# Two groups of a first expert mixture computed as chosen-expert tiles, their keys made in the steps of the attention that follows, and three swaps of order in the causal steps

### What is the reference?

```python
def mixture(x):                                   # applied twice, before and behind the focus
    xf = x.reshape(-1, H)                         # 4096 tokens, H = 128
    logits = xf @ Wr + br                         # 8 experts
    topk_w, topk_idx = top_k(logits, 2)           # only two experts of a token have a weight
    topk_w = softmax(topk_w)
    gate = sum(one_hot(topk_idx, 8) * topk_w[..., None], axis=1)
    h = relu(einsum('th,ehf->etf', xf, W1) + b1)  # 256 hidden channels for each expert
    y = einsum('etf,efh->eth', h, W2) + b2
    return einsum('te,eth->th', gate, y)

def focus(x):                                     # 16 heads of 8, at most 3 rounds
    q, k, v = ln(x) @ Wq, ln(x) @ Wk, ln(x) @ Wv  # k and v are made once
    for i in range(3):
        out = softmax(ln(q @ lq) @ ln(k @ lk).T) @ (v @ lv)
        q = q + out                               # unless converged
    return out @ Wo
```

### Which lines change?

In the first mixture groups 0 to 5 stay dense. Groups 6 and 7 become chunk 0 of chosen-expert tiles: ranked beside dense groups 0 to 2, run behind dense group 2, gathered back and added beside dense group 4. The second mixture keeps its two chunks (now 1 and 2). The keys of groups 0 to 3 are made in the mixture wholly, those of group 4 with their last part in the focus, and those of groups 5, 6 and 7 in steps 0 to 4, 4 to 8 and 8 to 12 of the first focus round. For this the whole first round is written out, and so are the dense groups of the first mixture. Buffers that both mixtures use for their chunks come in two places. In the causal steps VectorE takes the sums of head group 0 before the ffn's mixed inputs, TensorE takes the value products of head group 1 before the attention's output transposes, and ScalarE takes one evacuation and one layer norm's deviations earlier.

```diff
-NC = (NG - AHEAD) // 2
-ND = NG + AHEAD + 1
+FIRST = NG - 2
+ND = FIRST + AHEAD + 1
+CHUNKS = ((0,), (1, 2))
+NC = 3
+KEYS_LATE = FIRST - 2
...
-        LEAD = 5
+        LEAD = 13
...
-            with eng.Fori(0, (B - 3 - lead) // 2) as i:
-                one(i * 2 + lead, 1, i + lead // 2)
-                one(i * 2 + lead + 1, 0, i + lead // 2 + 1)
+            if it:
+                with eng.Fori(0, (B - 3 - lead) // 2) as i:
+                    one(i * 2 + lead, 1, i + lead // 2)
+                    one(i * 2 + lead + 1, 0, i + lead // 2 + 1)
...
+        def late_keys(it, b):
+            if it or not isinstance(b, int):
+                return []
+            return [(g, b - 4 * i) for i, g in enumerate(range(KEYS_LATE + 1, NG)) if 0 <= b - 4 * i <= 4]
...
+            # GpSimd
+            send(0, 0, CT // 2)
+            key_parts(0)
+            send(0, CT // 2, CT)
+            key_parts(1)
+            for w in range(CT // 2):
+                fetch(0, w)
+            for g in range(2, KEYS_LATE):
                 key_parts(g)
...
             # ScalarE, causal step
                 causal_exps(n, 4)
+                evacuate_group(n, 1)
                 if before:
                     causal_out(n - 1)
-                evacuate_group(n, 1)
                 causal_exps(n, 5)
...
+                if within(n, 0, B - 5):
+                    token_norm(norm1(n + 4), mv, lnv, rstd)
                 causal_exps(n, 7)
                 if ahead:
                     causal_values(n + 2)
                 value_sums(n)
-                if within(n, 0, B - 5):
-                    token_norm(norm1(n + 4), mv, lnv, rstd)
...
             # TensorE, causal step
                     elif hp == 4:
+                        causal_values(n, p, 1)
                         if before:
                             causal_out(b)
-                        causal_values(n, p, 1)
...
             # TensorE, focus step (VectorE, ScalarE alike)
                         for hp in range(HP):
                             pair_scores(n, p, half, hp)
-                            if (step, hp) == (2, 1):
-                                key_queries(NG - 1)
-                            if (step, hp) == (3, 1):
-                                key_values(NG - 1)
+                            for g, step in late:
+                                if (step, hp) == (2, 1):
+                                    key_queries(g)
+                                if (step, hp) == (3, 1):
+                                    key_values(g)
...
             # TensorE, order of the stages
-            mixture_groups(pe, lambda g, u: mixture(g, u, 0, True))
-            any_path(pe, fast_focus, general_focus)
...
+            for g in range(AHEAD):
+                mixture(g, g % 2, 0, True, more=lambda g, e: ahead(0, g, e))
             pe.wait_ge(sem("tile_in_0"), 16)
+            tiles(0)
+            for g in range(AHEAD, FIRST - 1):
+                mixture(g, g % 2, 0, True, more=lambda g, e: ahead(0, g, e))
+            any_path(pe, fast_focus, general_focus)
             for g in range(AHEAD):
-                mixture(g, g % 2, NG, False, more=ahead)
...
+                mixture(g, g % 2, FIRST, False, more=lambda g, e: ahead(1, g, e))
+            tiles(1)
+            mixture(AHEAD, AHEAD % 2, FIRST, False, more=lambda g, e: ahead(1, g, e))
...
             # VectorE, causal step
+                if before:
+                    causal_sums(b, 0)
                 if first:
                     mix_inputs(mix1(n + 3))
-                if before:
-                    causal_sums(b, 0)
                 row_maxima(n, 2)
```

More of the change, by code:

```diff
@@ L75, in macaron_kernel, with part, order_in @@
         made = {}
+        def part(c):
+            return min(c, 1)
+        def order_in(c):
+            return max(c - 1, 0)
         def sem(name):
@@ L246, in macaron_kernel @@
[L246 to L256, removed]
+        small = [free[2][:, 2048:4096], free[2][:, 0:2048]]
+        chunk_home = [(small[part(c)], order_in(c)) for c in range(NC)]
@@ L257, in macaron_kernel @@
+        slot_i = [[b[:, 1544 + 16 * i:1560 + 16 * i].bitcast(I32).rearrange("p (k t) -> p k t", k=2) for i in range(3)]
+                  for b in small]
         ahead_b = k_const[:, 0:P]
@@ L398, in macaron_kernel @@
[L398 to L403, removed]
+        def last_group(body, *more):
+            body(FIRST - 1, (FIRST - 1) % 2, *more)
@@ L584, in body @@
                         ahead = follow(n, b, 2)
-                        late = it == 0 and isinstance(b, int) and b == LEAD - 1
-                        if late:
-                            key_parts(NG - 1, late_parts)
+                        late = [g for g, step in late_keys(it, b) if step == 4]
+                        for g in late:
+                            key_parts(g, late_parts)
+                            if g == NG - 1:
+                                sp.wait_ge(sem("K_out"), (g + 2) * 48 * GB)
                         if ahead:
                             fast_operands(*ahead, p, half + 1)
-                        if late:
-                            sp.wait_ge(sem("K_out"), (NG + 1) * 48 * GB)
+                        for g in late:
+                            if g < NG - 1:
+                                sp.wait_ge(sem("K_out"), (g + 2) * 48 * GB)
                     fast_steps(sp, it, body)
             def general_focus():
-                key_parts(NG - 2)
-                key_parts(NG - 1)
+                for g in range(KEYS_LATE, NG):
+                    key_parts(g)
                 sp.wait_ge(sem("K_out"), (NG + 1) * 48 * GB)
@@ L687, in _ @@
             load_quad(0, 1)
+            for q in range(QUADS):
+                if q + 2 < QUADS:
+                    load_quad(0, q + 2)
+                store_quad(0, q)
+                if q == 1:
+                    key_parts(1)
+            for g in range(2, KEYS_LATE):
+                key_parts(g)
+            any_path(sp, fast_focus, general_focus)
+            biases(1)
+            results(0)
+            results(1)
+            first, second = CHUNKS[1]
+            sent(first)
+            load_quad(first, 0)
+            load_quad(first, 1)
             results(2)
-            for c in range(NC):
+            for c in CHUNKS[1]:
                 for q in range(QUADS):
@@ L1010, in _ @@
             any_path(pool, fast_focus, general_focus)
[L1012 to L1038, removed]
+            for c in CHUNKS[1]:
+                send(c, 0, CT)
+            for c in CHUNKS[1]:
                 for w in range(CT // 2):
@@ L1295, in mixture @@
                 m = base + g
-                front = g < AHEAD if more else not isinstance(g, int) or g < NG - 1
-                before = keys and not (isinstance(g, int) and g == 0)
+                front = g < (AHEAD if base else FIRST - 1)
+                before = keys and g > 0
                 hidden(m, 0)
@@ L1359, in fast_focus @@
             def fast_focus():
-                last_group(lambda g, u: mixture(g, u, 0, True, True))
+                last_group(lambda g, u: mixture(g, u, 0, True, True, more=lambda g, e: ahead(0, g, e)))
                 for it in range(MAX_ITER):
@@ L1541, in _ @@
-            for c in range(NC):
-                for i in range(SLOTS):
-                    if i == 0:
-                        act.wait_ge(sem("D_slots"), c * 2 + 1)
-                    tile_relu(c, i)
-                    if i % QT == 1 and i // QT + 1 < QUADS:
-                        quad_rows(c, i // QT + 1)
-                    if i == SLOTS - 3 and c + 1 < NC:
-                        quad_rows(c + 1, 0)
-            mixture(AHEAD, AHEAD % 2, NG, False, more=ahead)
+                    mix_logits(a + 1)
@@ new lines, in tiles @@
+            def tiles(k):
+                for c in CHUNKS[k]:
+                    for i in range(SLOTS):
+                        if i == 0:
+                            act.wait_ge(sem("D_slots"), c * 2 + 1)
+                        tile_relu(c, i)
+                        if i % QT == 1 and i // QT + 1 < QUADS:
+                            quad_rows(c, i // QT + 1)
+                        if i == SLOTS - 3 and c + 1 in CHUNKS[k]:
+                            quad_rows(c + 1, 0)
+            for g in range(AHEAD):
+                mixture(g, g % 2, 0, True, more=lambda g, e: ahead(0, g, e))
@@ L1966, in mixture @@
                 m = base + g
-                front = g < AHEAD if more else not isinstance(g, int) or g < NG - 1
-                before = keys and not (isinstance(g, int) and g == 0)
-                start = isinstance(g, int) and g == 0
+                front = g < (AHEAD if base else FIRST - 1)
+                before = keys and g > 0
+                start = g == 0
                 hidden(m, u, 0)
@@ L2196, in general_focus @@
             def general_focus():
-                last_group(lambda g, u: mixture(g, u, 0, True))
-                key_tokens(NG - 1)
```

(152 more changed lines are left out.)

603 lines of the change are left out of this document (301 added, 302 removed).

### What did one profiled run look like?

The page is one execution under the profiler, slowest core; times in us unless marked ns, Lnnn a source line. Parts: engine busy times, 40 slices in busy tenths (PEclk is TensorE's granted clock), DMA queues, the critical chain, the costliest instruction groups (busy, mean ns, idle before and its releaser), DMA issues. The chain is left out here.

```text
span 1534.8 us, 37569 instructions
## 1 busy us (share of the span) xinstructions
PE 1361.5 (89%) x11749; PEld 946.6 (62%) x11749; DVE 1013.5 (66%) x3281; ACT 869.0 (57%) x1595; POOL 499.0 (33%) x786
## 2 busy tenths in 40 slices
PE   4788888889859999999889999999889999899998
PEld 3566666666637777777555555555555555567876
DVE  3688888887736767676655665666666666676534
ACT  3566766766524434343657776777666667343543
POOL 5355556565320000001323333232322222003433
PEclk9799999999859999999999998999999999999999
DMA  5232231322120000000435553545444444001232
GB/s 147 73 84 56 69 82 46 77 70 59 39 64 22 11 12 10 11 10 15 123 98 137 128 130 95 135 114 134 114 110 108 108 113 104 3 8 49 93 105 76
DMA packets 75213, 116.69 MB, mean 76 GB/s; under 512 B 9401, under 2 KB 60753, under 8 KB 65876
## 3 DMA queue, kind: packets, MB, share of 16 engines
q1 hardware_dynamic: 73044, 111.05, 28.0%
q0 software_dynamic: 2048, 4.20, 0.9%
HBM read 85.72 MB, written 29.37 MB: 75 GB/s over the span
## 5 line engine op out<-in xcount | busy, mean ns | idle before, releaser
L1356 ACT ACTIVATE e_buf<-ps_q 128x1024 f32<-128x1024 f32 x192 | 196.5, 1023 | 100.8 <-PE ps_q L2068 100.5
L2079 PE MATMUL ps_o<-e_buf,v_st 128*32 128x256 f32 x3072 | 210.7, 393 | 4.6 <-POOL v_st L938 4.2
L1356 ACT ACTIVATE e_buf<-ps_k 128x1024 f32<-128x1024 f32 x192 | 195.6, 1019 | 18.1 <-PE ps_k L2068 16.1
L1931 PEld LDWEIGHTS ps_o<-w,e_buf 128*128 128x128 f32 x1536 | 185.0, 195 | 15.3 <-issue 13.9
L1931 PE MATMUL ps_o<-w,e_buf 128*128 128x128 f32 x1536 | 192.5, 280 | 0.0
L3023 DVE COPY o_sb<-ps_o 128x256 f32<-128x256 f32 x192 | 80.9, 422 | 109.7 <-PE ps_o L2079 65.1
L2497 DVE TENSOR_REDUCE mx<-ps_q 128x3 f32<-128x384 f32 x256 | 130.1, 547 | 34.0 <-PE ps_q L1635 34.0
L1173 ACT ACTIVATE e_buf<-ps_k 128x768 f32<-128x768 f32 x128 | 103.1, 806 | 57.9 <-PE ps_k L1646 56.4
L2068 PE MATMUL ps_q<-q_st,k_st 73*128 73x256 bf16 x768 | 119.8, 280 | 16.0 <-DMA q_st<-scr_q 15.1
L2079 PEld LDWEIGHTS ps_o<-e_buf,v_st 128*32 128x32 f32 x3072 | 81.4, 110 | 75.8 <-issue 34.6
L2068 PEld LDWEIGHTS ps_q<-q_st,k_st 73*128 73x128 bf16 x768 | 60.5, 98 | 102.4 <-issue 69.5
(11 more groups left out here) (397 smaller groups left out, 2931.5 us busy)
## 6 DMA issues: line engine op xcount, KB each, us to landing
q_st<-scr_q SPq DMA_DIRECT2D x64, 576.0 KB
k_st<-scr_k SPq DMA_DIRECT2D x192, 192.0 KB
scr_q<-parts SPq DMA_DIRECT2D x64, 192.0 KB, 2.1
scr_k<-parts SPq DMA_DIRECT2D x84, 64.0 KB
slots_in<-heads_out SPq DMA_DIRECT2D x2, 1536.0 KB
slots_out<-heads_out SPq DMA_DIRECT2D x12, 256.0 KB, 2.1
heads_out<-slots_in SPq DMA_DIRECT2D x10, 256.0 KB, 3.2
out_dram<-x SPq DMA_DIRECT2D x8, 256.0 KB
```

Source lines behind the costliest of these rows:

```text
L1356: act.activation(e_buf[g % 2][:, hp * 2 % HG:hp * 2 % HG + 2, :], (ps_q, ps_k)[hp % 2][:, :, :], ACT.Exp).then_inc(sem("fast_exp"), 1)
L1931: last = mm(ps_o[:, e % 2, t * P:(t + 1) * P], h_sb[e % 2][:, f, t * P:(t + 1) * P], w2[:, e * NF + f, :], start=f == 0, stop=f == NF - 1)
L2079: last = mm(ps_o[VW * j:VW * j + VW, g % 2, 0:T], v_st[p][:, kt, HG * g + j, :], e_buf[g % 2][:, j, kt * T:(kt + 1) * T], start=kt == 0, s ...
```

### How long did it take before?

| | |
|---|---|
| median of three runs | 1533.3 us |
| profiled execution: own time, span | 1536.57 us, 1534.8 us |
| PE (TensorE matmuls) busy | 1361.5 us (89%) |
| DVE (VectorE) busy | 1013.5 us (66%) |
| ACT (ScalarE) busy | 869.0 us (57%) |
| POOL (GpSimd) busy | 499.0 us (33%) |
| mean granted TensorE clock | 0.955 of full speed |

### What was predicted before the run?

The prediction took TensorE to bound the first mixture and the focus; 1533 us, less 31 in the mixture, plus 15 in the focus, nothing for the causal swaps, gave 1517 us, with a range of 1502 to 1531 us.

### Faster or slower?

New time over old: 0.9835, so faster.

The changed kernel takes 1511.05 us (median of four runs, 1510.04 to 1512.24); the ratio to the kernel before is 0.9835, with a 95% interval of 0.9808 to 0.9862. By the medians about 22 us are gone, by the ratio 25.

What follows compares the result with a forecast made beforehand.

Steps and rivals of the forecast that it cites:

- the chunk shortens the first mixture: First mixture: two dense groups (70 us) leave, 23 tiles (32 us) and 7 us of extras come; about 31 us shorter.
- what the keys of two groups cost in the focus: Focus: 9 us of TensorE work for two groups' keys, plus 3 us of waits each; 15 us longer.
- I give the two new groups 3 us each: Focus: waits on the keys' chain through VectorE, ScalarE and GpSimd, put at 3 us for each added late group.
- the first 72 us: Start of the focus before the change, holding its one late group: TensorE idle 12 us where 3 would be usual.
- the swaps in the causal steps count as nothing: Causal steps: the swaps move latencies of no saturated engine, so they were counted as no change in time.

### Why was the prediction right or wrong?

The time came within the range that was forecast, 1511 us where 1517 were named, and faster as forecast. The reasons given for it were mostly wrong: two errors of about 20 us cancelled, so the close hit was luck.

**Right: the chunk shortens the first mixture.** Two dense groups at 35 us each were to leave and 23 tiles with their ends, 39 us, to come, a gain of 31 us. The mixture fell from 289.0 to 252.8 us, 36 us. All tiles' output products lie in a stretch of under 40 us. The mechanism held, with the gain mis-sized by 5 us. Some 2 us of these are in the working: 980 records at 128 a group are 7.66 groups, and 275 us for them make 35.9 us a group, not 35.

**Wrong in size: what the keys of two groups cost in the focus.** The forecast was 15 us, made of 9 us of TensorE work for the two groups and 3 us of waits for each, with most of the idle time in the first focus steps before the change laid to the focus starting up. The first round grew from 188 to 224 us. The step that failed is "I give the two new groups 3 us each". A late group, one whose keys are made in the focus, spreads them over five steps, 0 to 4; steps 2 and 3 of it took 16.4 and 17.3 us, where steps without keys take about 10.6. Its steps 0 to 3 took 57.9 us together, 15.5 us more than four without keys. The keys' own work was sized about right (4.4 us of busy TensorE, where 4.5 were forecast), so waits and clock took about 11 us a group and not 3.

The focus does not only start slowly; the keys' chain was the slow thing in the first 72 us that the forecast read. TensorE stood 1.7 us in each of steps 2 and 3 because VectorE read the products out of their PSUM bank behind work for a later batch, and the same two waits of 1.7 us stand in the trace of the kernel before. A fall of TensorE's clock to 1.2 GHz stood in step 3, where the mean granted clock was 0.70. With VectorE reading the products first, and nothing else changed, the round took 205.8 us and the kernel 1492.9 us (0.9698 of the time before). So 6 us of the cost of each of the three late groups were these waits and falls. The other 5 us of waits and clock a group remain; with the reads moved the clock fell in step 1 (0.88), beside a wait of 1.7 us that no run took away. Writing the steps out was not tried without the keys; step 12, written out and with only a last key part in it, took 10.2 us, as steps in the loop before did.

**Wrong: that the swaps in the causal steps count as nothing.** The forecast said that they "move latencies of no saturated engine". This is the main cause of the measured outcome: with the three swaps alone, without the chunk and the late keys, the kernel ran at 0.9869 of the time before, 20 us; with the chunk, the late keys and the written-out steps alone it ran at 0.9978, 3 us and hardly to be told from none. Most of the swaps' gain is one of them: with VectorE taking the sums before the ffn's mixed inputs, alone, the ratio was 0.9874 (0.9838 to 0.9909), 19 us. By the ratios it is nearly all, by the profiled executions two thirds: the causal stage became 15.9 us shorter with this swap and 24.0 us with all three, and a causal step in the middle of the stage took 22.6 us, where it had taken 23.9 before and took 21.8 with all three. No engine is saturated there (PE is busy about 20.6 of 23.9 us in a step), but VectorE took its instructions in the order in which the kernel lists them, and TensorE waited once a step for a read that stood on VectorE behind 1.3 us of other work.

That wait was 0.88 us, and the ten steps that were compared became 1.26 us shorter with this swap alone. Steps at full clock became 0.8 us shorter, about the wait. The rest is TensorE's clock: seven of ten steps before held a fall to half speed and were 1.3 us longer for it; with this swap three did, and with the whole change none. Four falls fewer are 0.5 us a step. All seven falls began inside the wait or within 0.6 us behind it. That they went because the waits went is inferred from this; no run changed the clock by itself.

**What was not foreseen at all: which wait counts.** The longest wait in the causal steps, 1.2 us before the transposes of the attention's output, was taken away alone by taking the value products first. It fell from 12.1 to 0.2 us in the stretch, and the steps took 24.0 us where they had taken 23.9; half of it stood again before other instructions. The Trainium skill, page "Perfetto Trace Analysis", section "Optimization Strategy", advises to find the gaps on the engine in question, see what each waits for, and make that come sooner. The trace agrees for the gap of 0.88 us, where VectorE's read was made to come sooner. The larger gap of 1.2 us was closed in another way, with other TensorE work put in front of it, and that won nothing: here a gap's length did not tell what its removal was worth.

**Open.** The last 0.2 to 0.5 us of a step came with the deviations' swap beside the other two; it was not run alone. The second mixture's 2.9 us have no cause shown. With the causal swaps alone, which do not touch that stage, it was as much shorter (222.6 us against 225.6), and with the chunk and the late keys alone too (221.9); over all kernels that were run it took between 221.9 and 226.4 us.

### What carries over to other kernels?

In a stage where no engine is saturated, look for reads out of a shared PSUM bank that stand in an engine's order behind work with more slack, and move them up; try each wait by itself, since the longest may only hide the next one. Work moved into a stage that runs at 95% of TensorE is not priced by its products alone: price it by the steps of the same kernel that already carry such work, whole, and not by a guess of how much of their excess is something else. A total that comes out right proves none of its terms, so compare stage by stage before believing it.

### What did the runs show of the hardware that was not expected?

TensorE's granted clock fell to its lower level in causal steps where TensorE was counted busy about 21 of 24 us and its longest single wait was 1.3 us. A step with a clock of 0.93 over 24.5 us stood at half speed for 3.4 us of it ((1 - 0.93) x 2 x 24.5), and was 1.3 to 1.5 us longer than its like at full clock (22.71 and 24.00 us; 22.39 and 23.90 us). Taking one wait of 0.88 us out of each step thinned the falls from seven to three in ten steps, and with two of the swaps, or all three, none was left in the profiled executions. The kernel in which VectorE also reads the late keys' products first has the same causal steps, and one fall stood in its ten, so the count is not exactly repeatable. In the focus, the reads moved ahead took two waits of 1.7 us out of steps 2 and 3 of the second late group and the fall out of its step 3, and its step 1, at full clock until then (12.8 us), had a fall instead (14.3 us at 0.88).

The Trainium skill, page "TensorE: Matmul & The Clock Gate", section "A second HAM failure mode: psum-queue depth-cycling", describes a kernel in which many small pauses between groups of matmuls make the clock swing between its two levels, so that throughput is lost between bursts. The causal steps before the change agree with it: short waits, and a clock of 0.93 in seven of ten steps.
